# Ten products without a use taken out of each of four layers of an eight-core kernel

**Profile.** How to read it: one execution, slowest core, us unless ns; L and a number is a source line. 1 busy time by engine, 2 the same in 40 slices (tenths; PEclk the granted TensorE clock), 3 DMA queues, 4 the chain that set the end, 5 groups by cost and what they waited for, 6 DMA issues and landing times.

```text
span 168.9 us, 2827 instructions; the slowest of 8 cores (163.8 to 168.9 us)
## 1 busy us (share of the span) xinstructions
PE 143.7 (85%) x1031; PEld 97.3 (58%) x1031; DVE 87.7 (52%) x232; ACT 75.1 (44%) x248; POOL 65.7 (39%) x105
## 2 busy tenths in 40 slices
PE   7999799999897975798888889988888988669990
PEld 2577466656654643565645565766465756337890
DVE  0559779988362714653344442354535354265562
ACT  3284998984326431542153231052434415139600
POOL 4314787876161023351442412325325142652311
PEclk9999999999999699999999965599999999999997
DMA  5725999980000000000000000000000000000001
GB/s 102 183 88 56 339 242 301 323 340 20 0 0 4 0 0 0 0 4 0 0 4 0 0 0 6 2 0 0 0 4 0 4 0 0 0 0 4 0 0 31
DMA packets 3625, 8.69 MB, mean 51 GB/s; under 512 B 502, under 2 KB 2076, under 8 KB 3484
## 3 DMA queue, kind: packets, MB, share of 16 engines
q1 hardware_dynamic: 3444, 8.43, 17.5%
q10 hardware_dynamic: 168, 0.08, 0.3%
HBM read 8.36 MB, written 0.15 MB: 50 GB/s over the span
## 4 chain that ended last, share of the span: by engine, by line
PE 64%; ACT 10%; DVE 10%; POOL 8%; issue 4%; DMA 2%; POOLq 0%; DVEq 0%; ACTq 0%
PE psum L886 55%; ACT sq L456 4%; POOL rs L380 4%; PE psum L1021 3%; PE psum L957 3%; DVE Ht L742 2%; DMA Wt<-wt 2%; POOL hr L442 2%; DVE Hn L737 2%; ACT Hid L624 1%; DVE Gy L838 1%; PE psum L1103 1%; ACT Va L578 1%; ACT Bu L497 1%; PE psum L1188 1%
## 5 line engine op out<-in xcount | busy, mean ns | idle before, releaser
L380 POOL TENSOR_TENSOR rs<-ss,mhalf 128x1 f32<-128x1 f32 x28 | 15.4, 553 | 60.1 <-ACT sq L456 60.1
L886 PE MATMUL psum<-idle 128*128 128x512 bf16 (+2 forms) x109 | 34.5, 404 | 1.0 <-DVE idle L642 1.0
L886 PE MATMUL psum<-Ht,Wl 128*128 128x128 f32 x112 | 18.5, 309 | 4.7 <-DVE Ht L742 4.6
L417 POOL TENSOR_TENSOR Hc<-Hs,Crow 128x512 f32<-128x512 f32 x15 | 18.8, 1274 | 5.8 <-DVE Hs L704 3.4
L704 DVE TENSOR_TENSOR_SCAN Hs<-Da,psum 128x512 f32<-128x512 f32 x16 | 18.9, 1212 | 1.9 <-PE psum L957 0.9
L886 PEld LDWEIGHTS psum<-Ht,Wl 128*128 128x128 f32 x112 | 15.2, 208 | 8.1 <-DVE Ht L742 7.2
L442 POOL TENSOR_TENSOR hr<-hv,mhalf 128x8 f32<-128x8 f32 x8 | 13.2, 1647 | 13.1 <-DVE hv L828 13.1
L886 PEld LDWEIGHTS psum<-idle 128*128 128x128 bf16 x109 | 11.7, 109 | 9.4 <-issue 3.8
L456 ACT ACTIVATE sq<-psum 128x129 f32<-128x129 f32 x22 | 6.1, 279 | 24.4 <-PE psum L886 24.4
L886 PE MATMUL psum<-Hc,Cs 128*128 128x512 f32 x32 | 16.0, 593 | 0.0
L737 DVE TENSOR_SCALAR Hn<-psum,rs 128x128 f32<-128x128 f32 x16 | 5.6, 350 | 19.6 <-POOL rs L380 19.6
(11 more groups left out here) (207 smaller groups left out, 268.2 us busy)
## 6 DMA issues: line engine op xcount, KB each, us to landing
Wl<-wl SPq DMA_DIRECT2D x4, 705.0 KB, 17.2
Crow<-bc_rows SPq DMA_DIRECT2D x2, 640.0 KB, 10.3
Wd<-wd SPq DMA_DIRECT2D x1, 1092.0 KB, 21.7
Cs<-const SPq DMA_DIRECT2D x1, 679.0 KB, 13.2
Wa<-wa SPq DMA_DIRECT2D x2, 256.0 KB, 5.3
Crow<-bc_rows SPq DMA_DIRECT2D x1, 512.0 KB, 7.5
Wb<-wb SPq DMA_DIRECT2D x1, 384.5 KB, 5.0
Crow<-bc_rows SPq DMA_DIRECT2D x1, 256.0 KB, 6.1
```

What stands on the lines that cost most here:

```text
L380: pool.tensor_tensor(rs[:, t:t + 1], ss[:, t:t + 1], mhalf[:, 0:1], ALU.pow).then_inc(rstd, 1)
L417: pool.tensor_tensor(Hc[n % RING], Hs[n % RING], Crow[:, n:n + 1, :].broadcast_to((P, HALVES, S)), ALU.mult).then_inc(hc_ready, 1)
L886: return pe.matmul(dst, weights, rows, start=start, stop=stop, skip_group_check=shared)
```

**Timings so far.**

| | before |
|---|---|
| median of 3 runs (lowest to highest) | 168.71 us (168.37 to 171.14) |
| profiled execution, its own time | 170.69 us |
| its span on the slowest core, core 1 | 168.9 us |
| spans of the 8 cores | 163.8 to 168.9 us |
| TensorE products busy | 143.7 us (85%), 1031 of them |
| of these, products of `idle` | 34.5 us, 109 records |
| VectorE, ScalarE, GpSimd busy | 87.7, 75.1, 65.7 us |
| share of the chain that ended last: TensorE | 64% |

**Reference program.**

```python
x = x + _layernorm(_L0_attn_ref(_layernorm(x), ...))   # selective scan
x = x + _layernorm(_L0_ffn_ref(_layernorm(x), ...))    # tree of 256 leaves
x = x + _layernorm(_L1_attn_ref(_layernorm(x), ...))   # four layers, below
x = x + _layernorm(_L1_ffn_ref(_layernorm(x), ...))    # eight experts

for i in range(4):
    Yr = _retention(_layer_norm(X, ...), Wq[i], Wk[i], Wv[i], Wg[i], Wo[i], ...) + X
    X = gelu(_layer_norm(Yr, ...) @ W1[i]) @ W2[i] + Yr

def _retention(x, ...):
    Q, K, V = x @ Wq, x @ Wk, x @ Wv                   # 8 heads of 16, Q and K rotated
    Y = (Q @ K.T * decay) @ V                          # causal
    Y = head_norm(Y) * gn_s + gn_b
    return (swish(x @ Wg) * Y) @ Wo
```

**Modification.** The entries of FILL for `out`, `turn1`, `turn_y` and `turn2` become 0. That is (1 + 1 + 2 + 1) x 2 tiles = 10 products of `idle` in each of the four layers. The other entries, the order of the steps and every product of the computation stay.

```diff
 FILL = {
     "start": 9, "a_norm": 1, "a_rows": 1, "skip": 8, "y_out": 1, "turn_b": 16, "routes": 0, "turn_l": 9, "load_r": 6,
-    "keys": 0, "queries": 0, "out": 1, "up": 0, "down": 0, "turn1": 1, "turn_y": 2, "turn2": 1, "turn_x": 2, "gelus":
+    "keys": 0, "queries": 0, "out": 0, "up": 0, "down": 0, "turn1": 0, "turn_y": 0, "turn2": 0, "turn_x": 2, "gelus":
     0, "u": 3, "dtu": 2, "first": 3, "sums": (3, 2)}
```

**Outcome.** Run time went up by 12.5%.

The changed kernel takes 190.83 us (median of 6 runs, 190.57 to 193.36), against 170.76 us (168.37 to 171.14) for the kernel before in six runs, its three earlier ones among them. The ratio is 1.125, with a 95% interval of 1.112 to 1.139: clearly slower, by about 20 us.

What follows compares the result with a forecast made beforehand. It took the path to run over TensorE's queue in turns with VectorE, ScalarE and GpSimd, with TensorE's clock as the cost: 168.7 - 1.2 + 6.5 = 174.0 us, range 167.0 to 181.0 us.

Steps and rivals of the forecast that it cites:

- the forty products' own time: In TensorE's queue in the layers: forty products about 0.21 us apart, 8.5 us in all, mostly spent while the engine would wait.
- The gain: Time saved in the layers by removing the products: 1.2 us off, before the cost of the clock.
- the eight turns of the heads: Without fillers each turn of the heads starts 0.13 us earlier, signal deducted; eight such turns make 1.0 us.
- the rest: Fillers ahead of the output product and the norms' turns, mostly covered by waits or VectorE's queue: 0.2 us allowed.
- One to two more on the slowest core, the second one shorter: Further falls of TensorE's clock in the layers: about 4.8 + 1.7 = 6.5 us added.
- The 4.8 us for one long fall: Cost of one long clock fall, from two cores of the kernel before ending at 168.9 and 164.1 us.
- a third of 4.8 us: Estimated cost of the second, shorter clock fall, in proportion to its length: put at 1.7 us.
- Every half layer has such a stretch: Without fillers, thin stretches of TensorE come in every half layer, so further clock falls should come on most cores.

**Why the prediction was right in its direction and wrong in its size.**

The main cause: without the ten products TensorE's granted clock falls from 1.00 to 0.50 in the layers, and stays there for long. On the slowest core it stood at 0.50 from 102.5 to 174 us, and the seven half layers (a half layer runs from one product with the gate, Sg, to the next) took 87.08 us, against 67.22 us on a core of the kernel before that kept its clock in them. The median went from 170.76 to 190.83 us, and in each of the six executions the slowest core had a mean clock of only 0.754 to 0.780. With six of the ten products put back (one each ahead of the output product and of the two norms' turns) the kernel took 168.13 us, and no core fell in the layers from 75 to 135 us.

- That TensorE's clock would decide, and not the forty products' own time, was right. New waits are no part of the loss: at full clock the changed kernel's half layers take 9.55, 9.78, 9.46 and 9.58 us against 9.54, 10.08, 9.52 and 9.65 us before.
- The gain was put at 1.2 us: 1.0 us for the eight turns of the heads, 0.2 us for the rest. It was about 0.7 us. With only the products ahead of the turn of the heads left out, the seven half layers took 66.65 us at full clock (72.34 to 138.99) instead of 67.22 us, 0.57 us less. Of the other six of each layer, the one ahead of the first norm's turn cost 0.17 us once (the first half layer takes 10.28 us without it and 10.45 us with it); in the second to the fifth half layer all six saved 0.01 us at most. The gain of the turn of the heads was not the same 0.13 us eight times. In the third half layer Yn, the rows to be turned, was there early and the two products had held the turn up, which gave 0.30 us; in the first two the turn waited for Yn anyway, which gave nothing; and in the four others 0.05 to 0.07 us came through: there the turn starts earlier, but from its start to that of Gy, VectorE's next step, it now takes 0.37 us (118.88 to 119.25) where it took 0.31 us (118.62 to 118.93). Its weight load, which had started 0.12 us ahead of it while the unused products ran, now starts only with the turn.
- The step that failed was the size of the cost: "One to two more on the slowest core, the second one shorter", 6.5 us for the further falls of the clock. It took the length of a fall from the trace before, where the longest was some 10 us, as if the changed kernel would come back as soon. It did not: a half layer at half clock costs 4.1 to 4.4 us more, core 3 stayed down for 71.5 us, and its seven half layers became 19.9 us longer. The range ended at 181.0 us, nearly 10 us too low. That the falls lasted longer because the products are missing at half clock too is a guess that the runs do not isolate.
- Two smaller slips stand in the same sum. The 4.8 us for one long fall were the difference of two cores' whole spans; in the seven half layers the fall of 10.2 us cost 4.1 us (71.36 against 67.22 us), and 0.6 us of the rest lay ahead of the layers. And a third of 4.8 us is 1.6 us, not 1.7. Neither matters beside the length of the falls.
- That the clock would fall behind thin stretches was right, but the prediction, with "Every half layer has such a stretch", took the thinness of one stretch as reason enough, and it is not. The stretch behind which the clock had fallen on cores 0 and 1 before the change, busy for 1.09 of 2.00 us, is the one ahead of the 71.5 us fall too: from the product with Sg, over the turn of the heads and the output product, to the products of the scores TensorE was busy for 1.95 of 3.67 us without the products and 2.48 of 3.67 us with two of them. Yet in the changed kernel six of the eight cores ran through it at full clock and kept it. And with two products per tile put back, ahead of the output product and of the second norm's turn, four of eight cores fell at its end, though TensorE was busy for 2.49 of 3.67 us in it; with a third, ahead of the first norm's turn and so ahead of the stretch, none of the eight did. Each of these counts is of one execution.
- Not all places are worth the same. Five products per tile ahead of the query products, where TensorE is busy anyway, gave 186.95 us; five ahead of the turns of the keys, which in the last two layers stand in the waits, 176.83 us. Of three ways to put back four per layer, the one with a product ahead of the output product took 172.78 us, those without it 183.30 and 184.07 us. The cleanest pair is 172.78 against 183.30 us: same chip, same amount, and only one product moved from ahead of the first norm's turn to ahead of the output product. The amount has a part as well: six per layer gave 168.13 us, and the five per tile ahead of the query products left the clock at 1.00 from 120 to 140 us on all cores.
- The Trainium skill, page "TensorE: Matmul & The Clock Gate", section "Why this matters for your kernels", advises against long idle gaps of TensorE between bursts of products. By the length that it names, none of the gaps in the stretch ahead of the long fall would have mattered, the longest being 1.24 us; the measurement decides, and on two cores the clock fell behind short gaps alone. The same page's section "A second HAM failure mode: psum-queue depth-cycling" tells of a kernel in which TensorE "micro-idles between MM groups frequently enough that HAM oscillates" (MM is a product, HAM the page's name for what sets the clock by TensorE's activity). This case's trace agrees in part: the clock fell behind waits of 0.38 and 1.24 us, and six cores went back and forth between 1.00 and 0.50, but two stayed down for 71.5 us.

What stays open is on which cores a stretch brings the clock down, and what decides when the clock comes back. In one execution two cores stayed down for 71.5 us, while the others came back after 3.4 to 17.1 us with the same program. The places matter here too: with the two products ahead of each turn of the heads put back, or five per tile ahead of the query products, no fall lasted longer than 10.2 us, while with one ahead of each norm's turn three cores stayed down for some 41 us. No run here isolates why.

**What to carry to other kernels.**

A product that nobody reads cost nothing here where TensorE waited anyway (half layers of 9.45 to 9.78 us with and without six of them per layer), and helped to hold the clock that all products behind it ran at. Before taking such work out, or when adding it, look at the stretches where TensorE waits, and judge a kernel at full clock and at half clock apart, by a ruler such as one product that comes once per layer. One product of about 0.21 us ahead of each output product, eight in the whole kernel, added to one ahead of each norm's turn, went with a step from 183.30 to 168.13 us, measured on two chips (the kernel before took 169.15 us on the first and 170.68 us on the second); moved there from the first norm's turn, on one chip, with 183.30 to 172.78 us. The lengths of the falls of the old kernel (10.2 us at most) were no measure for those of the new one (71.5 us): what kept them short may be what was taken out. And one core that keeps its clock proves little, since the slowest of eight sets the time.

**What the runs showed of the hardware beyond what was expected.**

TensorE can stay at half clock while it is busy for 87% of 71.5 us. Its longest single wait in that time was 0.71 us, for 7.11 us it was busy without a break, and half layers took 13.60 or 13.93 us instead of 9.46 to 9.58 us. In the same execution another core with the same program was 15.9 us faster (173.1 against 189.0 us), and six cores kept the clock in the stretch behind which two lost it. So it seems to matter where a core is in its program when its clock is judged, which is argued from these rows and was not tested.
